# Early-fusion block on one core: the first twelve and last nine turns of the pipeline written out call by call

### What is the reference?

```python
h = concatenate([patches(x) @ tok_w.T + tok_b, txt], axis=1)          # 32 x 93 x 128
h = h + attn(layernorm(h))     # q, k = elu + 1, causal over the 32 sequences, 8 heads; layernorm(h + attn)
# experts, on hn = layernorm(h):
q = layernorm(hn @ Wq.T + bq) * g + b                                  # 8 heads of 64
s0, s1 = l2norm(q[:32]) @ l2norm(keys0).T, l2norm(q[32:]) @ l2norm(keys1).T   # 64 scores each
sc0, ix0 = top_k(s0, 16); sc1, ix1 = top_k(s1, 16)
fs, pos = top_k(sc0[:, None] + sc1[None, :], 16)                       # of 256 cells
fi = (ix0[:, None] + ix1[None, :])[pos]; w = softmax(fs)
h = h + sum(gelu(hn . down[fi]) * w * up[fi])
```

### What does the change do?

The stages compute what they did before. The lists change: on each engine `turn` and its loop give way to written-out calls for the first twelve turns and the last nine, in an order that is particular to each, with a loop of ten (PE) or eleven (ScalarE, VectorE, GpSimd) equal turns between. The pairs of dependent VectorE instructions that were one stage (statistics and their aggregate, reciprocal and scaled mean, floor and maximum, sum and reciprocal) become stages of their own that can stand apart. Setup pieces and the patch projection (now four calls, one a tile) stand singly between the stages. Each PE stage that reuses a PSUM bank is told the last reader of it by name in the call.

```diff
-            def ln2(t):
+            def ln2s(t):
                 dve.wait_ge(S["attn_ps"], t + 1)
-                V.bn_stats(stats[:, 1, :], small[:, 1, :]).then_inc(S["ln2_st"], 1)
-                dve.wait_ge(S["ln2_st"], t + 1)
-                V.bn_aggr(mv2[:, t, :], stats[:, 1, :]).then_inc(S["ln2"], 1)
+                V.bn_stats(stats[:, 1, :], small[:, 1, :]).then_inc(S["ln2s"], 1)
+
+            def ln2a(t):
+                dve.wait_ge(S["ln2s"], t + 1)
+                V.bn_aggr(mv2[:, t, :], stats[:, 1, :]).then_inc(S["ln2a"], 1)
...
-            def turn(i):
-                tile(blast, i - 384)
-                tile(zsum, i - 384)
-                tile(besta, i - 383)
-                tile(ln2, i - 380)
-                tile(topa1, i - 382)
-                tile(rstd2, i - 380)
-                tile(topa0, i - 382)
...
-                tile(one_hot, i - 385)
...
+            ln1a()
...
+            ln2s(0)
+            ln2a(0)
+            knrec()
+            khat_()
+            rs2_(0)
+            nm2_(0)
+            hbA()
+            ln3s(0)
+            ln3a(0)
+            rs3_(0)
+            nm3_(0)
+            ln1b()
+            ln2s(1)
+            ln2a(1)
+            rs2_(1)
+            nm2_(1)
+            ln3s(1)
+            topa0(0)
+            ln3a(1)
+            topa1(0)
...
+            for i in range(12, 23):
+                topb0(i - 3)
+                topb1(i - 3)
+                flo(i - 2)
+                idxa1(i - 3)
+                idxb1(i - 3)
+                idxb0(i - 3)
+                bestb(i - 4)
+                rs3_(i - 1)
+                ngm(i - 2)
+                blast(i - 4)
+                zs(i - 4)
+                ln2s(i)
+                nm3_(i - 1)
+                ln2a(i)
+                topa0(i - 2)
+                rs2_(i)
+                zr_(i - 4)
+                nm2_(i)
+                topa1(i - 2)
+                besta(i - 3)
+                resta0(i - 2)
+                idxa0(i - 2)
+                ln3s(i)
+                nrec(i - 2)
+                ln3a(i)
+                brest(i - 3)
+                one_hot(i - 5)
+                resta1(i - 2)
...
+            blast(23)
+            one_hot(21)
+            zs(23)
+            zr_(23)
+            one_hot(22)
+            one_hot(23)
...
+            attn_ps(0, "hnT", 0)
+            hnT_ps(1, "yn", 0)
+            kT()
+            b2()
+            qk_ps(1, "at", 0)
+            hn2T_ps(0, "hnT", 1)
+            v_ps(1, "ot", 0)
+            conv0("wcc", 0)
...
+            vTa_ps(0, "kbd", 0)
+            blt()
...
+            qc_ps(0, "v", 1)
+            at_ps(1, "pos", 1)
...
+            var_ps(0, "hn2T", 0)
+            ot_ps(1, "sq", 0)
...
+            vTb_ps(0)
+            attn_ps(1, "sigma", 0)
...
+            scores_ps(0, "at", 1)
...
+            for i in range(13, 23):
+                norms_ps(i - 3, "outc", i - 9)
+                at_ps(i - 1, "pos", i - 1)
+                hist1(i - 7, "hs2", i - 8)
+                kt2(i - 6)
+                ot_ps(i - 1, "v", i - 1)
+                scores_ps(i - 3, "at", i - 1)
+                attn_ps(i - 1, "ngm", i - 3)
...
```

More of the change, by code:

```diff
@@ L312, in qk_ps @@
                 pe.wait_ge(S["hnT"], t + 1)
[L313 removed]
+                empty(pe, prior)
                 for c in range(2 * CH):
@@ new lines, in _ @@
+            idbf()
+            hn(0)
+            hnT(0)
+            neg(0)
+            exp(0)
+            pos(0)
+            bl0()
+            maskc()
+            kns()
+            bl1()
+            v(0)
+            at(0)
+            gsc()
+            bhc()
+            ot(0)
+            hn(1)
+            std2(0)
+            yn(0)
+            cselc()
+            hnT(1)
+            kbd_c()
+            std3(0)
+            wgc()
+            wcc()
+            hn2(0)
+            neg(1)
@@ new lines, in _ @@
+            hn2T(0)
+            exp(1)
+            pos(1)
+            bl2()
+            v(1)
+            bclT_c()
+            sdB()
+            sq(0)
+            at(1)
+            act.wait_ge(S["set_pool"], 1)
+            sigma(0)
+            ot(1)
+            vT(0)
+            hn(2)
+            std2(1)
+            vsq(0)
+            yn(1)
+            scores(0)
+            hnT(2)
+            std3(1)
+            gelu(0)
+            hn2(1)
+            neg(2)
+            hn2T(1)
@@ new lines, in _ @@
+            pos(2)
+            v(2)
+            exp(2)
+            sq(1)
+            sigma(1)
+            nstd(0)
+            idx_f(0)
+            vsq(1)
+            vT(1)
+            at(2)
+            es(0)
+            ot(2)
+            std2(2)
+            hn(3)
+            yn(2)
+            scores(1)
+            hnT(3)
+            act.wait_ge(S["set_pool"], 1)
+            sel(0)
+            std3(2)
+            ctexp(0)
+            neg(3)
+            pos(3)
+            exp(3)
@@ new lines, in _ @@
+            hn2(2)
+            nstd(1)
+            tokc()
+            v(3)
+            at(3)
+            ot(3)
+            hn2T(2)
+            idx_f(1)
+            ktA1(0)
+            std2(3)
+            hn(4)
+            yn(3)
+            sq(2)
+            hnT(4)
+            ktA2(0)
+            sigma(2)
+            ktA3(0)
+            es(1)
+            vsq(2)
+            vT(2)
+            neg(4)
+            ctexp(1)
+            pos(4)
+            exp(4)
+            std3(3)
@@ new lines, in _ @@
+            scores(2)
+            sel(1)
+            v(4)
+            hs2(0)
+            hn2(3)
+            hn2T(3)
+            hs1(0)
+            at(4)
+            sq(3)
+            ktA1(1)
+            nstd(2)
+            ktA2(1)
+            sigma(3)
+            ktA3(1)
+            ot(4)
+            vT(3)
+            outc(0)
+            vsq(3)
+            hs2(1)
+            scores(3)
+            std2(4)
+            hn(5)
+            yn(4)
+            hs1(1)
+            hnT(5)
@@ new lines, in _ @@
+            std3(4)
+            gelu(1)
+            idx_f(2)
+            pos(5)
+            neg(5)
+            exp(5)
+            outc(1)
+            hn2(4)
+            v(5)
+            hn2T(4)
+            gelu(2)
+            sq(4)
+            ctexp(2)
+            at(5)
+            sigma(4)
+            sel(2)
+            ot(5)
+            nstd(3)
+            vT(4)
+            hn(6)
+            sdC()
+            std2(5)
+            yn(5)
+            scores(4)
+            hnT(6)
@@ new lines, in _ @@
+            idx_f(3)
+            vsq(4)
+            es(2)
+            neg(6)
+            pos(6)
+            exp(6)
+            ktA1(2)
+            ktA2(2)
+            ktA3(2)
+            v(6)
+            ctexp(3)
+            nstd(4)
+            at(6)
+            ot(6)
+            sel(3)
+            std2(6)
+            hn(7)
+            std3(5)
+            yn(6)
+            hs2(2)
+            hnT(7)
+            es(3)
+            hs1(2)
+            hn2(5)
+            neg(7)
@@ new lines, in _ @@
+            hn2T(5)
+            exp(7)
+            v(7)
+            pos(7)
+            ktA1(3)
+            ktA2(3)
+            sq(5)
+            outc(2)
+            ktA3(3)
+            gelu(3)
+            at(7)
+            sigma(5)
+            ot(7)
+            vT(5)
+            hn(8)
+            std3(6)
+            vsq(5)
+            std2(7)
+            hs2(3)
+            yn(7)
+            scores(5)
+            hnT(8)
+            idx_f(4)
+            hs1(3)
+            std3(7)
@@ new lines, in _ @@
+            hn2(6)
+            neg(8)
+            hn2T(6)
+            pos(8)
+            exp(8)
+            v(8)
+            hn2(7)
+            outc(3)
+            hn2T(7)
+            sq(6)
+            ctexp(4)
+            nstd(5)
+            at(8)
+            sigma(6)
+            ot(8)
+            vT(6)
+            sel(4)
+            hn(9)
+            std2(8)
+            vsq(6)
+            scores(6)
+            idx_f(5)
+            yn(8)
+            hnT(9)
+            es(4)
@@ new lines, in _ @@
+            pos(9)
+            neg(9)
+            exp(9)
+            sq(7)
+            v(9)
+            sigma(7)
+            std3(8)
+            at(9)
+            nstd(6)
+            vT(7)
+            vsq(7)
+            ot(9)
+            scores(7)
+            hn(10)
+            std2(9)
+            idx_f(6)
+            ktA1(4)
+            yn(9)
+            hnT(10)
+            hn2(8)
+            ctexp(5)
+            sel(5)
+            ktA2(4)
+            es(5)
+            hn2T(8)
@@ new lines, in _ @@
+            es(6)
+            pos(10)
+            neg(10)
+            exp(10)
+            ktA3(4)
+            v(10)
+            sq(8)
+            at(10)
+            ctexp(6)
+            sigma(8)
+            sel(6)
+            std3(9)
+            ot(10)
+            ktA1(5)
+            ktA2(5)
+            vT(8)
+            nstd(7)
```

(609 more changed lines are left out.)

939 lines of the change are left out of this document (641 added, 298 removed).

### What did one profiled run look like?

One profiled execution on the slowest core, in us unless ns is written; L12 is line 12 of the kernel. 1 busy time (PEld: TensorE's weight loads), 2 busy tenths in 40 slices (PEclk: granted clock), 3 DMA queues, 4 the chain that ended last, 5 costly groups with the idle time before them and its releaser, 6 DMA issues.

```text
span 776.8 us, 19055 instructions
## 1 busy us (share of the span) xinstructions
PE 615.0 (79%) x5319; PEld 512.6 (66%) x5342; DVE 664.7 (86%) x5536; ACT 542.9 (70%) x982; POOL 335.1 (43%) x470
## 2 busy tenths in 40 slices
PE   4558877987888898898889879878977987774465
PEld 3447765766777687777768767767866776563354
DVE  1300756899999999999999999999999999999971
ACT  4535567776878878887887878779887885744441
POOL 2011213433444544654454464445546444533443
PEclk9756997888988989898898999989997998785675
DMA  7200000000000000000000000000000000000000
GB/s 181 110 0 1 1 1 0 3 1 1 3 5 2 5 6 2 5 5 5 2 5 6 2 5 6 5 2 5 5 4 3 5 6 2 5 5 4 3 5 11
DMA packets 9923, 8.37 MB, mean 11 GB/s; under 512 B 2389, under 2 KB 8762, under 8 KB 9690
## 3 DMA queue, kind: packets, MB, share of 16 engines
q1 hardware_dynamic: 9818, 7.16, 3.4%
HBM read 5.63 MB, written 1.52 MB: 9 GB/s over the span
## 4 chain that ended last, share of the span: by engine, by line
DVE 65%; PE 18%; ACT 8%; issue 6%; POOL 2%; DMA 0%; SPq 0%; POOLq 0%; DVEq 0%; ACTq 0%
DVE ohlo L969 11%; DVE idx L875 8%; DVE idx L870 7%; DVE rest L860 7%; DVE top L855 6%; DVE top L865 5%; DVE clast L950 4%; DVE wh L972 3%; DVE crest L936 3%; PE wide L315 3%; DVE ctop L943 2%; DVE ctop L930 2%; PE wide L332 2%; DVE ohhi L965 1%; PE mid L365 1%
## 5 line engine op out<-in xcount | busy, mean ns | idle before, releaser
L1026 POOL TENSOR_TENSOR qks<-exs,poss 128x1024 f32<-128x1024 f32 x24 | 56.4, 2351 | 183.6 <-DVE wh L972 124.9
L969 DVE TENSOR_SCALAR ohlo<-kt 128x256 bf16<-128x256 bf16 x768 | 107.0, 232 | 0.0
L1056 POOL TENSOR_TENSOR cell<-sv 128x64 f32<-128x64 f32 (+1 forms) x144 | 58.6, 442 | 65.3 <-issue 53.4
L870 DVE FIND_INDEX8 idx<-top,scs 128x8 uint32<-128x64 f32 x384 | 75.6, 218 | 0.0
L875 DVE FIND_INDEX8 idx<-top,rest 128x8 uint32<-128x64 f32 x384 | 75.1, 219 | 0.0
L860 DVE MATCH_REPLACE8 rest<-top,scs 128x64 f32<-128x64 f32 x384 | 74.9, 209 | 0.0
L315 PE MATMUL wide<-hnTs,wqk 128*128 128x128 f32 x384 | 70.0, 360 | 0.7 <-ACT hnTs L577 0.7
L315 PEld LDWEIGHTS wide<-hnTs,wqk 128*128 128x128 f32 x384 | 69.1, 278 | 1.2 <-ACT hnTs L577 1.2
L446 PE MATMUL hist<-wh,ohlo 128*128 128x48 bf16 x1536 | 49.9, 188 | 19.0 <-ACT hs L696 12.3
L446 PEld LDWEIGHTS hist<-wh,ohlo 128*128 128x128 bf16 x1536 | 48.8, 99 | 23.1 <-issue 13.7
L1030 POOL TENSOR_TENSOR ygs<-yns,gam 128x128 f32<-128x128 f32 x24 | 10.9, 455 | 111.5 <-ACT yns L612 111.5
(11 more groups left out here) (176 smaller groups left out, 1878.7 us busy)
## 6 DMA issues: line engine op xcount, KB each, us to landing
hs<-in_xT_dram SPq DMA_DIRECT2D x1, 1536.0 KB
out_dram<-out_sb SPq DMA_DIRECT2D x93, 16.0 KB, 1.5
h_all<-in_txt_dram SPq DMA_DIRECT2D x4, 240.0 KB, 5.0
wqk<-in_wqkT_dram SPq DMA_DIRECT2D x1, 512.0 KB, 3.7
wtok<-in_tok_wT_dram SPq DMA_DIRECT2D x1, 384.0 KB
h_all<-in_txt_dram SPq DMA_DIRECT2D x4, 64.0 KB, 2.1
wv<-in_wvT_dram SPq DMA_DIRECT2D x1, 256.0 KB, 3.7
fwq<-in_ffn_wq_dram SPq DMA_DIRECT2D x1, 256.0 KB
```

The costliest lines, as they stand in the source:

```text
L870: last = V.max_index(idx[:, n, 0:8], top[:, n, 0:8], scs[:, n, :])
L969: V.tensor_scalar(ohlo[:, :, i, :], lo, i - MIDDLE, None, ALU.is_equal)
L1056: last = G.tensor_tensor(c[:, :, first:first + rows * cols].rearrange("p m (a b) -> p m a b", a=rows), lists[:, :, 0, a:a + rows].rearrang ...
```

### How long did it take before?

| | us |
|---|---|
| time, median of 3 runs | 782.68 (779.93 to 786.98) |
| profiled execution, its own time | 778.58 |
| its span | 776.8 |
| PE, VectorE, ScalarE, GpSimd busy | 615.0, 664.7, 542.9, 335.1 |
| granted TensorE clock, mean | 0.842 |

### Faster or slower?

Run time went down by 4.8%.

The changed kernel takes 746.21 us (median of 4 runs, 744.44 to 749.51) against 783.64 us for the kernel before: ratio 0.9519, 95% interval 0.9472 to 0.9565. The profiled execution took 744.44 us, with a span of 742.7.

The account below looks back on a forecast made before the run. The prediction took VectorE to bound the kernel, busy 664.7 us in a span of 776.8. Its terms, 22 + 8 - 3 = 27 us off 782.7, gave 756 us, range 741 to 773.

Parts of the forecast that it names:

- The first term: Start of the kernel: ranking of tile 0 begins near 58 us instead of 79.95, 22 us earlier.
- The second term: After the first ranking, later tiles some 25 us apart: VectorE idles 10 to 14 us against 21, giving 7 to 10.
- the middle can give nothing: Middle of the kernel: no gain, as VectorE is busy 198.4 of 200 us there.
- The end: Last three one-hot stages: two waits for the histogram cost about 3 us more; the 16 us tail stays.
- The strongest way to the other side: Repeated turns: VectorE waits for PE's attention product or halved clock, 2 us in 19 turns, 38 us, giving 794; slower 0.06.

### Why the time fell by more than predicted

The prediction said 27 us less; the medians differ by 37 us and the spans of the two profiled executions, to which the terms below belong, by 34.

**The main cause is the order of the calls in the first turns.** With the written-out start alone, and the order of before behind it, the kernel took 747.2 us against 787.5, a ratio of 0.9495; the whole change has 0.9519. With the old start and all the rest of the change it took 799.9, of which some 11 us come from the joint of two orders. VectorE's idle time in the first 160 us is 86.7 us before, 46.1 after and 47.5 with the new start alone. This is the mechanism that the prediction named: tile 0's second half no longer waits for two turns of other tiles, VectorE gets its first ranking earlier, and what bounds the rest is VectorE's work. Which of the calls that moved at the start count most was not tried one by one.

**The first term was mis-sized.** The prediction had ranking begin near 58 us, 22 us earlier than before; it begins at 49.26, which is 30.7 us earlier. It gave no working for the 58 us. What the trace shows is that PE's pieces on the way are shorter than in the start before. There PE ran at the lower of its two levels: the granted clock in 40 to 60 us was 0.50 (1.2 GHz), after 20 us in which PE was busy only 11.62; in the changed kernel PE is busy 19.05 of the 20 us from 40 to 60 instead of 12.38 and the clock is 1.00 (2.4 GHz). The sixteen score products of tile 1 in the timelines before and after:

```profile
43.99 2.08 PE L332 MATMUL wide<-qks 64*128 64x128 f32 x16
```

```profile
40.32 1.16 PE L355 MATMUL wide<-qks 64*128 64x128 f32 x16
```

With the three groups of products behind them in the chain (2.00 against 1.09 us, 0.80 against 0.42, 1.72 against 0.91) that is some 3 us of the 8.7 by which ranking begins before 58 us; what the rest comes from stays open.

The Trainium skill, "TensorE: Matmul & The Clock Gate", section "What's actually happening", ties the level to how busy PE has been; the granted clock of 40 to 60 us agrees in both kernels.

**The clock gives a part and is not the main cause.** The kernel before with products added only to keep PE busy had a clock of 0.88 in 40 to 60 us, began ranking at 76.2 us and gained 0.8% (interval 0.4 to 1.2%). Over the first 160 us, though, its clock was 0.82, against 0.81 before and 0.96 in the changed kernel, so that it tells only of that stretch. As an estimate, if every PE piece on the way to the first ranking in the kernel before had the length that the same piece has at the higher level in these traces (1.12 us instead of 2.03 for score products, for one), ranking would begin about 10 us earlier, a third of the 30.7. What the clock gives between there and 160 us was not separated from the order.

The new order also has ScalarE load its function tables less often: 96 loads of 1.28 us instead of 120, 5 instead of 7 of them before the first ranking and 3 instead of 4 on the chain to it. That is 1.3 us of the chain, and no run tries it alone.

**The second term held, and was a little too small.** From the first ranking to 160 us VectorE was to idle 7 to 10 us less, with tiles some 25 us apart; it idles 10.4 us instead of 21.3, and the rankings of the first five tiles begin 25 us apart in the mean (49.2, 75.3, 105.4, 126.5 and 149.0 us).

**The step "the middle can give nothing" was wrong in both directions, and by luck the two errors nearly cancel.** Between 160 us and the last tiles VectorE's idle time rises from 5.2 to 19.8 us, while its busy time over the whole kernel falls from 664.7 to 654.0 us with the same instructions. The prediction took busy time as work that no order can change. But where the next instruction does not need the result of a small one, it starts before the small one has ended, and where it does, only after: between 200 and 560 us the 128x1 reciprocals, of some 0.15 us each, were followed by the next start after 185 ns in the mean before and 65 ns after. Putting the pairs back side by side in the changed kernel cost 2.3%: busy time 670.3 us instead of 654.0, 765.0 us in all. Of these 16 us of busy time, 5 are another effect, the scaled means that then fall into GpSimd's work (9.6 us instead of 4.4). Nor is all of the fall from before the pairs': 3.6 us of the 10.7 are the first instructions of the one-hot stage (18.8 to 15.2 us), which in the last three tiles of the kernel before ran beside GpSimd. The Trainium skill, "VectorE: DVE Perf Modes", section "The DRAIN you can't avoid", reports that a chain of copies took as long with a semaphore after each as without. No run here takes a semaphore away; what the traces compare is a next instruction that needs the result with one that does not, 0.18 us against 0.06 to the next start.

**What the pairs give, the new middle and end take.** The new start with the old middle and end, pairs side by side, is as fast as the whole change. With the pairs side by side the new middle and end are slower than the old ones, 765.0 us against 747.2. Separating the pairs in the old order made it slower, 755.0 against 747.2 us at ratios of 0.9599 and 0.9495 (the intervals just touch), and one reason that its trace shows is GpSimd's work, which moved into the one-hot stage (25.6 us for its first instructions instead of 18.9). So the separation was worth something only in the order that was made for it. By stretch it is the end more than the middle that takes: from 600 us on, VectorE idles 33.4 us with the new middle and end and the pairs side by side, and 21.2 us with the old ones. The new start and middle with the old end, or a better order of the waits, was not tried.

**The end took more than said.** The prediction had the last tiles cost 3 us, by two waits for the histogram; these are there, 3.67 and 4.20 us where one of 3.46 us was, and after 700 us the idle time is 2.5 us higher. But of the 14.6 us that the middle idles more, over half lies in the written-out last nine turns as well: between 600 and 700 us VectorE idles 9.5 us, and 1.1 before. The waits of this stretch in the changed kernel (us in total, times, longest):

```profile
DVE top L1651 <- ACT scs L990: 3.5, 2, 2.0
DVE ohhi L1764 <- ACT kt L1035: 3.0, 1, 3.0
DVE ctop L1726 <- ACT cte L1008: 1.4, 1, 1.4
DVE ohhi L1764 <- issue: 1.2, 1, 1.2
```

**The strongest way to the other side came in small part.** The prediction feared 2 us of waits in each of 19 repeated turns. VectorE's loop has eleven of them, from 300 to 597 us, and between 300 and 600 us it idles 6.4 us (2.7 before), 0.6 a turn.

**The patch projection in pieces is no main source.** In one go at its old place the kernel took 751.4 us, a ratio of 0.9562 with an interval of 0.9498 to 0.9626, which overlaps that of the whole change.

### What carries over to other kernels?

Where one engine bounds a software pipeline and one list of stages serves every turn, look at how long that engine idles until the pipeline is full: here 87 of 777 us, half of which came back by letting the first tile run straight through. Busy time is no lower bound: it fell by 10.7 us here with the same instructions, as short ones that each needed the one in front were set apart and some ran less beside another engine. An order is worth what all engines do in it together; a good piece of it set into another order (pairs apart, a new middle behind an old start) gave nothing or cost time.

### What did the runs show of the hardware?

An instruction of VectorE that runs beside one of GpSimd can take two to four times as long: four one-hot instructions 0.62 us alone and 1.28 beside GpSimd's products, a scaled mean of 128x1 0.16 us and 0.62. How much longer goes by what is left of GpSimd's instruction: with the pairs side by side the scaled mean began 0.02 us behind the start of a GpSimd product in eleven tiles and ended with it, 0.6 us later; in the changed kernel it began in the last 0.15 us of such a product in ten tiles and took 0.16 to 0.17. The Trainium skill, "SBUF — State Buffer", section "Who interferes with whom", tells of a port pair that the two share and that one holds for a whole instruction; these times agree with it.
